# Third transpose group of the last attention batch in a bank of the values, and the score quad ahead of it in each batch's first slot

**Profiler page.** One profiled execution on the slowest core, in us unless ns is written; L12 is line 12 of the kernel. 1 busy time (PEld: TensorE's weight loads), 2 busy tenths in 40 slices (PEclk: granted clock), 3 DMA queues, 4 the chain that ended last, 5 costly groups with the idle time before them and its releaser, 6 DMA issues. The chain is left out here.

```text
span 1114.0 us, 30421 instructions
## 1 busy us (share of the span) xinstructions
PE 1048.9 (94%) x11938; PEld 915.0 (82%) x11938; DVE 696.0 (62%) x1849; ACT 626.2 (56%) x1229; POOL 395.3 (35%) x416
## 2 busy tenths in 40 slices
PE   3799999999999999999999999998889889999998
PEld 2679889898898888988889888896667778888887
DVE  6755666666766666666676666666567454555555
ACT  1546776767667777667777677776423232222322
POOL 5233252332523415234152341500325534444431
PEclk9869999999999999999999999999999699999999
DMA  5222130330303303023030330202200005333331
GB/s 169 56 75 65 28 90 4 88 81 16 91 15 83 76 16 95 16 77 81 16 91 16 80 77 16 67 2 70 63 2 2 1 3 133 114 117 99 108 122 57
DMA packets 37761, 69.01 MB, mean 62 GB/s; under 512 B 4848, under 2 KB 29168, under 8 KB 37632
## 3 DMA queue, kind: packets, MB, share of 16 engines
q1 hardware_dynamic: 37632, 67.23, 21.9%
HBM read 66.11 MB, written 1.11 MB: 60 GB/s over the span
## 5 line engine op out<-in xcount | busy, mean ns | idle before, releaser
L929 DVE CUSTOM_DVE_ANT_0 probs<-scores,mask 128x384 f32<-128x384 f32 (+1 forms) x384 | 200.5, 572 | 138.4 <-PE attn_out L705 77.0
L726 PE MATMUL turned<-ident_f,probs 128*128 128x128 f32 (+1 forms) x1664 | 235.0, 279 | 14.9 <-ACT probs_t L862 8.6
L853 ACT ACTIVATE probs<-probs,neg_max 128x1601 f32<-128x1601 f32 x128 | 208.4, 1629 | 13.9 <-DVE neg_max L937 13.8
L726 PEld LDWEIGHTS turned<-ident_f,probs 128*128 128x128 f32 (+1 forms) x1664 | 184.1, 141 | 29.7 <-ACT probs_t L862 9.5
L862 ACT ACTIVATE probs_t<-turned 128x512 f32<-128x512 f32 x376 | 167.4, 482 | 17.0 <-PE turned L726 17.0
L656 POOL TENSOR_TENSOR out_masked<-out_copied,group 128x512 f32<-128x512 f32 x32 | 33.3, 1041 | 289.6 <-ACT out_copied L869 289.6
L1263 PE MATMUL turned<-x_high,wgu_parts 128*128 128x512 f32 x400 | 127.7, 401 | 1.5 <-POOL wgu_parts L1042 0.9
L184 POOL TENSOR_TENSOR ctx_parts<-ctx_raw,ctx_parts 128x768 fp32r<-128x768 f32 x64 | 115.0, 1797 | 5.1
L943 DVE COPY probs_t<-turned 128x512 f32<-128x512 f32 x136 | 93.7, 689 | 18.1 <-PE turned L726 16.6
L1527 ACT ACTIVATE acts_high<-gated 128x512 fp32r<-128x512 f32 x50 | 31.6, 632 | 110.5 <-DVE gated L1416 102.2
L705 PE MATMUL scores<-keys_hi,queries 32*128 32x384 f32 (+1 forms) x768 | 87.5, 403 | 4.8 <-DVE neg_max_chunks L929 2.5
(11 more groups left out here) (228 smaller groups left out, 1990.1 us busy)
## 6 DMA issues: line engine op xcount, KB each, us to landing
ctx_raw<-in_ctx_t SPq DMA_DIRECT2D x48, 384.0 KB, 3.3
mask<-in_mask SPq DMA_DIRECT2D x32, 400.2 KB, 6.4
ctx_raw<-in_ctx_t SPq DMA_DIRECT2D x16, 450.0 KB, 3.8
wgu<-in_w_gu SPq DMA_DIRECT2D x25, 256.0 KB, 3.8
combine_rows<-combine_rows SPq DMA_DIRECT2D x20, 256.0 KB, 3.7
wdn<-in_w_dn SPq DMA_DIRECT2D x25, 128.0 KB, 3.7
combine_rows<-combine_rows SPq DMA_DIRECT2D x4, 448.0 KB, 3.8
combine_rows<-combine_rows SPq DMA_DIRECT2D x4, 384.0 KB, 3.6
```

The source lines that it names most:

```text
L726: mm = pe.transpose(bank_t[g % 2][0:rows, q * P:(q + 1) * P], sm[(u // 4) % 2][u % 4][:, lt * P:lt * P + rows], ident_f[:, :])
L853: act.activation(sm[m][j][:, :], sm[m][j][:, :], ACT.Exp, bias=nmin[:, m, j:j + 1], scale=-1.0, accum_out=sums[s][:, 4 * m + j:4 * m + j + ...
L929: dve.tensor_tensor_reduce(out=sm[m][j][:, CO[c]:CO[c] + CH[c]], in0=bank_4[j][:, 0:CH[c]], in1=mk[s][:, CO[c]:CO[c] + CH[c]], scale=-1.0, ...
```

**Starting point.**

| what | value |
|---|---|
| time, median of 3 runs | 1114.6 us (1113.16 to 1117.05) |
| time of the profiled execution | 1115.77 us |
| its span | 1114.0 us, 30421 instructions |
| TensorE matmuls busy | 1048.9 us (94%) |
| VectorE busy | 696.0 us (62%) |
| ScalarE busy | 626.2 us (56%) |
| GpSimd busy | 395.3 us (35%) |
| mean granted TensorE clock | 0.975 |

**Reference program.**

```python
# B, N, C = 16, 64, 256; L = 1601; 16 heads of 16 columns
q = w8a8_linear(layernorm(x), wq, bq)               # (16 heads, 64, 16) per batch
k = ctx @ wk.T + bk                                 # (16 heads, 1601, 16)
v = ctx @ wv.T + bv
scores = einsum('bhnd,bhld->bhnl', q, k) / sqrt(16) + mask[:, None]
attn = softmax(scores, axis=-1)
o = einsum('bhnl,bhld->bhnd', attn, v)
x = x + w8a8_linear(o, wo, bo)                      # int8-valued rows and weights
# then: x = x + retention(layernorm(x)); x = x + experts(layernorm(x))
```

**Change tried.** In the last batch, group 2 is turned into the bank of the values that the slot's own product does not use, and waits for the copy of the product of two slots before. ScalarE copies it instead of group 1, and VectorE copies group 1 instead of group 2. There the score quad stands between groups 2 and 3, and what follows in that bank (tokens, front steps) waits for ScalarE's copy. In the first slot of each other batch the score quad stands ahead of groups 2 and 3 rather than behind them. All other slots keep their order.

```diff
--- before.py
+++ after.py
@@ -155,6 +155,10 @@
             def copies_dve(n):
 
                 return n + max(n - ENDS, 0)
+
+            def turned_bank(n, u, g):
+
+                return bank_v[(u + 1) % 2] if n >= ENDS and g == 2 else bank_t[g % 2]
 
             def after(e, s, n):
 
@@ -712,18 +716,24 @@
                     if g == 0:
                         pe.wait_ge(s_exp, n + 1)
                         if n > ENDS:
-                            pe.wait_ge(s_td, copies_dve(n))
+                            pe.wait_ge(s_td, copies_dve(n) - 1)
                         else:
                             after(pe, s_ta, copies_act(n) - 1)
                     elif g == 1:
                         after(pe, s_ta, copies_act(n))
-                    elif (g == 2) == (n < ENDS):
+                    elif n >= ENDS:
+                        if g == 2:
+                            pe.wait_ge(s_oc, n - 1)
+                        else:
+                            pe.wait_ge(s_td, copies_dve(n) + 2)
+                    elif g == 2:
                         pe.wait_ge(s_ta, copies_act(n) + 1)
                     else:
                         pe.wait_ge(s_td, copies_dve(n) + 1)
+                    bank = turned_bank(n, u, g)
                     for q, lt in enumerate(range(4 * g, min(4 * g + 4, LT))):
                         rows = LAST if lt == LT - 1 else P
-                        mm = pe.transpose(bank_t[g % 2][0:rows, q * P:(q + 1) * P],
+                        mm = pe.transpose(bank[0:rows, q * P:(q + 1) * P],
                                           sm[(u // 4) % 2][u % 4][:, lt * P:lt * P + rows], ident_f[:, :])
                     mm.then_inc(s_t, 1)
 
@@ -800,22 +810,35 @@
                                 pe.wait_ge(s_klo, 9)
                             after(pe, s_oc, n - 1)
                             values(pe, u % PAIRS - 1, bank_v[(u + 1) % 2])
-                        turn(i, u, 2)
-                        turn(i, u, 3)
                         hh, c = (h + 2, 0) if j == 3 else (h + 1, j + 1)
-                        if not (last and hh > 3):
+                        if n >= ENDS:
+                            turn(i, u, 2)
+                            if hh < 4:
+                                scores(i, hh, c)
+                            turn(i, u, 3)
+                        elif u % PAIRS == 0:
+                            scores(i, hh, c)
+                            turn(i, u, 2)
+                            turn(i, u, 3)
+                        else:
+                            turn(i, u, 2)
+                            turn(i, u, 3)
                             scores(i, hh, c)
                         if u % PAIRS == 4 and not (first and u == 4):
                             if valued:
                                 pe.wait_ge(s_vo, VN * (b + 1) + u % PAIRS)
                             else:
                                 pe.wait_ge(s_oc, n - 1)
+                            if n >= ENDS:
+                                pe.wait_ge(s_ta, copies_act(n) + 1)
                             tokens(b - 1, 1 - u // PAIRS, bank_v[(u + 1) % 2])
                         if u in (8, 10, 14) and not first:
                             if valued:
                                 pe.wait_ge(s_vo, VN * (b + 1) + u % PAIRS)
                             else:
                                 pe.wait_ge(s_oc, n - 1)
+                            if n >= ENDS:
+                                pe.wait_ge(s_ta, copies_act(n) + 1)
                             front_pe(pe, i - 1, {8: 0, 10: 1, 14: 2}[u], bank_v[(u + 1) % 2])
                         if not (first and u == 0):
                             pv(n - 1, u - 1 if u else SLOTS - 1, 2 * i + (u - 1) // PAIRS, project)
@@ -856,11 +879,11 @@
                 def turned_out(i, u, g):
                     n = SLOTS * i + u
                     act.wait_ge(s_t, 4 * n + g + 1)
-                    if g == (0 if n < ENDS else 1):
+                    if g == (0 if n < ENDS else 2):
                         after(act, s_pv, n - 1)
                     rows, k = (LAST, 1) if g == 3 else (P, 4)
                     act.activation(pt[u % 2][0:rows, 4 * g:4 * g + k, :],
-                                   bank_t[g % 2][0:rows, 0:k * P].rearrange("p (t n) -> p t n", t=k), ACT.Copy).then_inc(s_ta, 1)
+                                   turned_bank(n, u, g)[0:rows, 0:k * P].rearrange("p (t n) -> p t n", t=k), ACT.Copy).then_inc(s_ta, 1)
 
                 def out_copied(n, u):
 
@@ -885,7 +908,7 @@
                         late = j == 3 and not (last and u + 1 >= SLOTS)
                         if early:
                             exp(i, u + 1)
-                        turned_out(i, u, 0 if n < ENDS else 1)
+                        turned_out(i, u, 0 if n < ENDS else 2)
                         if project:
                             keys_high(act, 4 * (h % 2) + j, 9 + n, bank_v[u % 2])
                         if late:
@@ -963,7 +986,7 @@
                             turned_out(i, u, 1)
                         else:
                             turned_out(i, u, 0)
-                            turned_out(i, u, 2)
+                            turned_out(i, u, 1)
                         if not (last and h >= 2):
                             keys_low(dve, 4 * (h % 2) + j, 9 + n, bank_v[u % 2])
                         hh, c = (h + 2, 0) if j == 3 else (h + 1, j + 1)
```

**Effect.** Change in run time: -0.55%.

| | before | after |
|---|---|---|
| time, median of 8 runs each | 1115.66 us (1111.81 to 1118.36) | 1109.36 us (1105.04 to 1113.15) |
| span of the profiled execution | 1114.0 us | 1107.2 us |
| start of the first copied product (`out_copied`) | 80.15 us | 82.11 us |
| from there to the start of the last copied product | 714.20 us | 705.79 us |
| from there to the end | 319.65 us | 319.30 us |

The ratio of after to before is 0.9945, with a 95% interval of 0.9922 to 0.9967: the change takes off 0.55%, some 6.1 us. The two profiled executions differ by 8.4 us within attention, of which 2.0 us are lost again ahead of it, where nothing was changed. Over the six profiles of this study that first stamp lies between 79.94 and 83.08 us in no order that follows the changes, and it is part of the scatter of the times.

A forecast was written before the change was run, and what follows sets the result against it. TensorE was taken to bound the attention stage. From 1114.6 us, 3.1 us for the first slots and 0.3 us for the last batch came off, giving 1111.2 us, between 1108.8 and 1113.6.

The forecast's parts named there:

- The first slots: First slot of each batch but the last: group 2's 0.21 us wait for ScalarE's copy comes back 15 times, 3.1 us.
- the two terms: Attention stage: 3.1 us from the first slots and 0.3 us from the last batch, both taken off 1114.6 us.
- the low end: 1108.8 us: 0.35 us gained in each first slot, and a last batch that keeps its 1 us.
- The high end: 1113.6 us: half of the first slots' gain moves into the next slot's wait for ScalarE, which copies group 2 later.
- 0.4 us kept in the last batch: Last batch: of over 1 us gained by the fourth slot, only 0.4 us outlasts the fifth slot's wait for the exponential.
- twice 0.2 us given back: Last slots, without scores: some 0.2 us a slot lost in two of them, group 3 waiting for two VectorE copies.
- The wait of 0.34 us at group 0 after the short slot: Group 0 of first slots: the other half of the 29 waits, some 0.34 us each, stays.
- The failed step: Last batch: slots with scores gain, a later exponential and double copies take most back; net about 0.3 us.
- the slots with scores: Last batch: VectorE masks sooner, TensorE gains some 0.2 to 0.7 us a slot, over 1 us by the fourth.
- the exponential of the next head: Last batch: begun at 774.65, it must now follow group 2's copy; the fifth slot waits, 0.4 us of gain outlasts it.
- the slots without scores: End of last batch: group 3 waits for two 0.69 us VectorE copies; some 0.2 us given back in two slots.
- The forecast way to the slower side: Late ScalarE costs following slots 0.3 us fifteen times, last slots lose 1 us: 1117.0 us; slower by over 0.3%, chance 0.06.

**Why the time fell, and where the prediction was off.**

The kernel got 6.1 us faster (1115.66 to 1109.36 us, ratio 0.9945) because TensorE waits less for copies out of its banks at two places. A slot's time is taken here from one copied product to the next; the eight slots of the last batch are u=8 to 15, of which u=8, 9 and 10 have score quads. The first slots of the batches give 3.4 us. The last batch gives 4.1 us, the larger part, from 34.39 to 30.30 us at the same granted clock: with the score quad put right behind group 2, and group 2 in a bank of the values, the quad no longer stands behind a copy by VectorE. In the profiled pair another 0.75 us there is a stretch at half clock that the execution before happened to have. The sum, 7.5 us, lies inside the interval of the ratio (3.7 to 8.7 us).

**The direction and the time** were right: 1111.2 us was forecast, 1109.36 measured, between the 1108.8 and 1113.6 us that were given. But one of the two terms was off by a factor of more than ten, and that the time still fell inside the range is in part luck: the forecast started from 1114.6 us, the median of three runs, where eight runs give 1115.66, and 7.5 us off 1114.6 would be 1107.1, below the low end. Two of its sums do not come out either. The high end, half of the first slots' gain lost, would be about 1112.8 us and not 1113.6; and 0.4 us kept in the last batch less twice 0.2 us given back is nothing, not 0.3 us.

**The first slots** came out near the forecast, which was "the 0.21 us should come back 15 times, 3.1 us", with the score quad ahead of groups 2 and 3 so that ScalarE's copy is over when group 2 comes. With that edit alone the kernel took 0.9976 of the time before, and its 14 first slots behind the first product summed to 3.40 us less. The size differs in its parts, and that they add up to nearly the forecast is luck. Without a front step a first slot gained only 0.14 to 0.15 us. Before and after, such a slot on TensorE:

```profile
623.61 0.77 PE L726 MATMUL turned<-ident_f,probs 128*128 128x128 f32 x5 [0.20 <-ACT probs_t L862]
624.31 0.45 PE L705 MATMUL scores<-keys_hi,queries 32*128 32x384 f32 x3
```

```profile
623.18 0.77 PE L736 MATMUL turned<-ident_f,probs 128*128 128x128 f32 x5
624.01 0.86 PE L764 MATMUL kv_proj<-probs_t,values 128*32 128x128 f32 x24
```

The row behind the keys starts 0.27 us sooner, but the product, now right behind the transposes, starts 0.83 us after them, where the score quad started 0.70 us after them: 0.13 us is lost again. Six of the slots with a front step gained 0.37 to 0.38 us, because its small matmuls fit into those 0.83 us, where before they had pushed the product back by another 0.21 us. The wait of 0.34 us at group 0 after the short slot stayed, as forecast, and ScalarE's later copy of group 2 delayed nothing.

**The failed step is the last batch:** a gain of "0.2 to 0.7 us a slot", of which only 0.4 us was to outlast the next exponential, and 0.2 us a slot given back in two later slots, 0.3 us net. It measured 4.1 us. Three things were wrong in it.

First, the slots with scores. The three of them gained 0.92, 1.10 and 1.05 us; the fourth slot, which has none, gained 0.13. Before, each slot with scores was a ring: VectorE masks four banks (2.0 us), copies group 0 (0.69 us), TensorE then turns groups 2 and 3 and makes the scores, and only then VectorE masks again. From masking to masking it took 4.61 us:

```profile
762.81 0.56 DVE L929 CUSTOM_DVE_ANT_0 probs<-scores,mask 128x384 f32<-128x384 f32 x1 [0.56 <-PE attn_out L705]
...
766.49 0.44 PE L705 MATMUL scores<-keys_hi,queries 32*128 32x384 f32 x3
...
767.42 0.56 DVE L929 CUSTOM_DVE_ANT_0 probs<-scores,mask 128x384 f32<-128x384 f32 x1 [0.57 <-PE scores L705]
```

The change takes VectorE's copy out of the scores' way. Group 2 and the quad follow group 1 at once, and VectorE's masking and its two copies, now one stretch of 1.28 us, follow each other with idle times of 0.20 to 0.29 us for the scores, 3.4 to 3.5 us in all. In the slot from 761.17 to 764.47 us TensorE has no wait at all, so there its own work sets the time:

```profile
760.06 0.56 DVE L952 CUSTOM_DVE_ANT_0 probs<-scores,mask 128x384 f32<-128x384 f32 x1 [0.25 <-PE attn_out L709]
...
763.56 0.56 DVE L952 CUSTOM_DVE_ANT_0 probs<-scores,mask 128x384 f32<-128x384 f32 x1 [0.29 <-PE attn_out L709]
```

The forecast saw that VectorE could mask sooner, but gave no working for its 0.2 to 0.7 us a slot. Adding up the durations of TensorE's rows would give a gain of that size, 0.5 us, and it is not what the trace does. For one changed slot these rows add up to about 3.9 us (transposes 1.09, 0.60 and 0.32, the score quad 0.79 from its first start to its last end, the product 0.86 and 0.25), but the slot from start to start is 3.30 us, against 4.40 before. Matmuls overlap the ends of the ones before them: the eight transposes are listed at 1.09 us, and the next group starts 0.93 us after they start. Before, it started 1.80 us after them, so the wait listed as 0.71 us cost 0.87. The Trainium skill, "Trainium Kernel Development and Optimization", section Performance Expectations, says that matmul busy time is a bad metric for how close a kernel is to roofline, because matmuls are pipelined; the overlap in this slot agrees with the reason that it gives.

Second, the exponential of the next head. It does now follow the copy of group 2, and it does set the start of the fifth slot. But the forecast went by its stamp in the old trace, 774.65 us, and let only 0.4 us of the gain pass it, while it starts 2.06 us after its own slot's first transposes, against 1.69 us before. The delay within the slot is 0.37 us, of which some 0.2 us reached the fifth slot's first transposes; the slot itself moved with the gain of the ones before, and all 3.2 us of the first four slots reached the end.

Third, the slots without scores. The double copy was priced by group 2's old wait of 0.35 us, and ScalarE's part was left out: before, group 3 also waited, for ScalarE's copy of group 1, which stood behind an exponential of 1.6 us. In the kernel with only the first slots changed, u=13 has both:

```profile
781.53 0.66 PE L726 MATMUL turned<-ident_f,probs 128*128 128x128 f32 x4 [0.35 <-DVE probs_t L945]
...
782.65 0.33 PE L726 MATMUL turned<-ident_f,probs 128*65 128x128 f32 x1 [0.47 <-ACT probs_t L864]
```

After, one wait of 0.51 us for VectorE takes the place of both, and the intervals of u=12 and 13 went from 5.06 and 3.74 to 4.69 and 3.21 us at full clock. Only u=15 lost 0.15 us to the double copy, made up by u=14 and the end.

**That the whole gain of the last batch needs both edits** is what the intervals of single profiles show. With group 2 in the bank of the values but the scores behind group 3, the four slots with most of the gain took 0.20 us less than with the last batch untouched: VectorE stood idle 1.24 us for scores that waited behind its own copy. With the scores ahead of groups 2 and 3 but the banks of before, they took 1.46 us less: masking stood in VectorE's queue behind a copy of group 2 that TensorE had not yet turned. With both edits they took 3.20 us less. The order of the change itself, the scores between groups 2 and 3, was not run with the banks of before. By the medians the edits are not told apart: against 1116.64 us before, the whole kernel took 1112.44 us with the bank alone and 1111.64 with both edits of the last batch, and what shortened the first beyond its last batch is open.

**The forecast way to the slower side** (ScalarE late in every first slot, and 1 us lost to the double copy) did not occur: the slots after a first slot kept their 5.7 us, and u=14, 15 and the end took 7.87 us in both kernels.

**What to carry to other kernels.**

Where two engines hand work to and fro, write down the ring from one instruction of an engine to the same one of the next round. A reordering pays only if it takes a hand-over out of the ring; one half of such a change may show almost nothing (0.20 of 3.20 us here, the other 1.46), so the halves should not be judged one at a time. Size a stretch of matmuls by start-to-start times of the trace, not by a sum of the durations of its rows, and carry a gain through a later wait by that wait's place within its slot, not by its stamp in the old trace.

**What the runs showed of the hardware.**

The granted clock fell to 1.2 GHz for some 3.4 us in the last batch of the profile before. The windows of that stretch, with busy time by engine and then the granted clock in the third column from the end:

```profile
774.00:776.00 2.00, 0.82 (x10) 0.60 (x13) 1.12 (x5) 1.91 (x2) 0.00 (x0) 1.00 0.00 0
776.00:778.00 2.00, 1.88 (x40) 1.60 (x40) 1.73 (x4) 1.60 (x5) 0.00 (x0) 1.00 0.04 8
778.00:780.00 2.00, 0.97 (x10) 0.80 (x10) 1.15 (x4) 1.47 (x4) 0.79 (x2) 1.00 0.00 0
780.00:782.00 2.00, 2.00 (x39) 1.91 (x41) 1.08 (x3) 0.10 (x1) 0.00 (x0) 0.72 0.00 0
782.00:784.00 2.00, 2.00 (x27) 1.90 (x20) 0.28 (x1) 1.29 (x2) 0.85 (x1) 0.50 0.00 0
```

It fell after a stretch with two idle waits of 1.18 and 1.15 us. The kernel with only the first slots changed has the same last batch, and its clock stayed at 2.4 GHz there: the fall is not tied to the code alone. It cost 0.75 us, the difference between the two kernels in the two slots concerned. The other five profiles have no such stretch in attention after 78 us.

The other thing was the start of attention, which moved by up to 3.1 us between profiles (79.94 to 83.08 us) with the same work ahead of it. That is half of the whole gain. The unchanged work behind attention moved more, from 315.09 to 319.65 us. The times of whole runs roughly go with the mean granted clock: of 18 runs of the kernel before, the seven at 0.974 took 1117.0 to 1120.1 us and the one at 0.980 took 1111.8. So the intervals within attention, which mostly agree to a few hundredths of a microsecond from profile to profile where nothing was changed, tell the edits apart far better than single spans do.
